# Three more blocks of tile 0 normalised by VectorE, ScalarE centring the last tile, and new instruction orders on every engine

### Which function is being tuned?

```python
def mixer(x):                      # attention-like part: a diagonal recurrence
    delta = softplus(x @ Wdelta + bdelta)
    cum = clip(cumsum(delta * -softplus(A)), -20, 20)
    B = delta * (x @ Wb + bb)
    h = exp(cum) * cumsum(B * exp(-shifted(cum)))
    return h @ Wc + bc + x @ Wd + bd

def ffn(x):                        # channel mixer, x_prev is x one step earlier in time
    xr = mu_r * x + (1 - mu_r) * x_prev
    xk = mu_k * x + (1 - mu_k) * x_prev
    return sigmoid(xr @ W_r.T) * (square(relu(xk @ W_k.T)) @ W_v.T)

x = x + LN(mixer(LN(x)))           # x is (2, 4096, 512) float32, LN without weights
x = x + LN(ffn(LN(x)))
```

### What does the change do?

In tile 0 block 2 is normalised by VectorE too (blocks 1 and 3 were already), and GpSimd stops at the inverse deviation for blocks 1 to 3, leaving out the two products that make ScalarE's bias. For the last tile VectorE writes only the negated mean, and ScalarE subtracts it from the block. The lists of TensorE, ScalarE, VectorE, GpSimd and the DMA queue are reordered in first, loop and last.

```diff
@@ constants @@
+        ON_DVE = (1, 2, 3)
+        def scales_left_out(n):
+            return len(ON_DVE) if not isinstance(n, int) else sum(tb < n for tb in ON_DVE)
@@ GpSimd, ln1_scales, t == 0 @@
-                    scales(0, tb, 1, tb + 1, tb)
+                    if tb in ON_DVE:
+                        inverse_std(0, slice(tb, tb + 1), tb + 1, tb)
+                    else:
+                        scales(0, tb, 1, tb + 1, tb)
@@ VectorE, first @@
                 xn_first_block(1)
-                weight_lo(0, 0)
-                a_negative()
+                xn_first_block(2)
                 xT_lo_block(0, 0)
                 xn_first_block(3)
                 xT_lo_block(0, 1)
-                mix_col0(0, 0, 0)
+                weight_lo(0, 0)
                 xT_lo_block(0, 2)
                 xT_lo_block(0, 3)
...
@@ GpSimd, first @@
                 weight_lo(6, 0)
-                weight_lo(6, 1)
                 weight_lo(7, 0)
                 weight_lo(7, 1)
+                att_scale(0, 0)
+                weight_lo(6, 1)
                 weight_lo(8, 1)
-                att_scale(0, 0)
+                weight_lo(8, 2)
@@ ScalarE, first, tile 1 to tile 0's k_product @@
                 mix_round(0, 0, 0)
                 mix_round(0, 0, 1)
+                decay(1)
+                mix_round(0, 0, 2)
+                scale_prev(0, 1, 0)
+                mix_round(0, 0, 3)
                 xn_block(2, 0, 0)
-                mix_round(0, 0, 2)
-                mix_round(0, 0, 3)
-                scale_prev(0, 1, 0)
                 xn_block(2, 0, 1)
-                decay(1)
@@ ScalarE, loop @@
                 mix_round(u, 0, 2)
+                mix_round(u, 0, 3)
+                scale_prev(u, 1, 0)
                 xn_block(t + 1, 1 - par, 0)
-                mix_round(u, 0, 3)
                 xn_block(t + 1, 1 - par, 1)
...
@@ VectorE, loop @@
-                att_stats(t, par, 1)
+                mix(u, 1, 3)
                 mix_lo_part(u, 1, 0)
                 mix_lo_part(u, 1, 1)
+                att_sum(t, par, j, 2)
                 mix_lo_part(u, 1, 2)
                 mix_lo_part(u, 1, 3)
...
@@ TensorE, loop @@
                 k_product(u, 2)
+                k_product(u, 3)
                 att_h(t, 0)
                 att_h(t, 1)
-                k_product(u, 3)
@@ the last tile @@
-            def centre_last(tb):
+            def mean_last(tb):                                   # VectorE
                 dve.wait_ge(mvd[3], 4 * NT - 3 + tb)
-                v.tensor_scalar(gated(NT - 1, tb), gated(NT - 1, tb), mv[:, 3, tb, 0:1], None, ALU.subtract).then_inc(centred, 1)
+                v.tensor_scalar(nmr[:, 3, tb:tb + 1], mv[:, 3, tb, 0:1], -1.0, None, ALU.mult).then_inc(nm[3], 1)
+            def centre_last(tb):                                 # ScalarE
+                act.wait_ge(nm[3], 2 * NT - 1 + tb)
+                nc.scalar.activation(gated(NT - 1, tb), gated(NT - 1, tb), ACT.Identity,
+                                     bias=nmr[:, 3, tb:tb + 1]).then_inc(centred, 1)
@@ VectorE, last @@
                 y_add_last(1)
+                gate_half(0)
                 gate_stats(u, 2)
-                gate_half(0)
-                centre_last(2)
+                gate_half_stats(0)
                 gate_half(1)
-                gate_half_stats(0)
+                mean_last(2)
                 gate_half_stats(1)
                 gate_halves_joined()
+                mean_last(3)
                 y_add_last(2)
-                centre_last(3)
                 y_add_last(3)
```

More of the change, by code:

```diff
@@ L244, in first @@
                 load_block(0)
+                load_vectors()
                 load_block(1)
                 load_block(2)
-                load_vectors()
                 load_block(3)
                 load_weight(0)
+                load_weight(3)
                 load_weight(1)
                 load_weight(2)
+                load_weight(4)
                 load_x(1, 0)
-                load_weight(3)
+                load_weight(7)
+                load_weight(6)
                 load_weight(8)
-                load_weight(6)
-                load_weight(4)
                 load_weight(5)
-                load_weight(7)
                 load(0, 0, 0)
@@ L430, in first @@
                 att_h(0, 2)
+                t1(1, 1)
                 t1(1, 2)
@@ L435, in first @@
                 proj_z(1)
-                att_x(1, 2)
+                proj_b(1)
                 att_x(1, 3)
@@ L439, in first @@
                 t2(0, 1)
-                att_x(1, 0)
+                att_x(1, 1)
                 t2(0, 2)
                 t2(0, 3)
-                proj_b(1)
-                att_x(1, 1)
+                att_x(1, 0)
+                att_x(1, 2)
                 k_product(0, 0)
@@ L490, in last @@
                 att_x(NT - 1, 0)
+                proj_b(NT - 1)
                 att_x(NT - 1, 1)
-                proj_b(NT - 1)
+                att_x(NT - 1, 2)
                 k_product(NT - 2, 0)
@@ L495, in last @@
                 k_product(NT - 2, 2)
-                k_product(NT - 2, 3)
                 att_h(NT - 1, 0)
                 att_h(NT - 1, 1)
-                att_x(NT - 1, 2)
+                k_product(NT - 2, 3)
                 att_h(NT - 1, 2)
                 att_x(NT - 1, 3)
+                att_h(NT - 1, 3)
                 r_product(NT - 2, 0)
-                att_h(NT - 1, 3)
                 r_product(NT - 2, 1)
                 r_product(NT - 2, 2)
+                r_product(NT - 2, 3)
                 t2(NT - 1, 0)
-                r_product(NT - 2, 3)
                 t2(NT - 1, 1)
@@ L641, in first @@
                 load_exp_log()
+                a_softplus()
                 xn_block(0, 0, 0)
-                a_softplus()
+                xT_hi_block(0, 0)
+                xT_hi_block(0, 1)
                 weight_hi(0, 0)
-                xT_hi_block(0, 0)
-                xn_block(0, 0, 2)
-                xT_hi_block(0, 1)
                 xT_hi_block(0, 2)
                 xT_hi_block(0, 3)
+                weight_hi(1, 0)
                 weight_hi(2, 0)
                 weight_hi(2, 1)
-                weight_hi(1, 0)
                 weight_hi(2, 2)
+                weight_hi(3, 0)
                 weight_hi(2, 3)
                 softplus_exp_log(0)
-                weight_hi(8, 0)
+                weight_hi(7, 0)
                 xn_block(1, 1, 0)
-                weight_hi(3, 0)
-                weight_hi(8, 1)
                 xn_block(1, 1, 1)
+                weight_hi(7, 1)
                 weight_hi(6, 0)
                 decay(0)
-                weight_hi(7, 0)
-                weight_hi(7, 1)
+                weight_hi(8, 0)
                 xT_hi_block(1, 0)
                 weight_hi(7, 2)
-                weight_hi(6, 1)
                 xn_block(1, 1, 2)
                 xT_hi_block(1, 1)
-                weight_hi(6, 2)
+                weight_hi(8, 1)
+                xT_hi_block(1, 2)
+                xn_block(1, 1, 3)
+                xT_hi_block(1, 3)
+                weight_hi(6, 1)
                 weight_hi(8, 2)
-                xn_block(1, 1, 3)
-                xT_hi_block(1, 2)
-                xT_hi_block(1, 3)
                 weight_hi(8, 3)
                 softplus_exp_log(1)
+                weight_hi(6, 2)
                 x1n_block(0, 0, 0)
@@ L702, in first @@
                 k_hi(0, 0)
+                weight_hi(7, 3)
+                k_relu(0, 1)
+                scale_prev(0, 1, 1)
+                scale_prev(0, 1, 2)
                 k_square(0, 0)
-                weight_hi(7, 3)
-                scale_prev(0, 1, 2)
-                k_relu(0, 1)
+                k_hi(0, 1)
+                k_square(0, 1)
                 scale_prev(0, 1, 3)
-                k_hi(0, 1)
                 k_relu(0, 2)
-                k_square(0, 1)
                 k_hi(0, 2)
@@ L715, in first @@
                 mix_round(0, 1, 2)
+                k_hi(0, 3)
                 mix_round(0, 1, 3)
@@ L742, in step @@
                 scale_prev(u, 0, 2)
+                scale_prev(u, 0, 3)
                 mix_round(u, 0, 0)
-                scale_prev(u, 0, 3)
                 mix_round(u, 0, 1)
                 mix_round(u, 0, 2)
+                mix_round(u, 0, 3)
+                scale_prev(u, 1, 0)
                 xn_block(t + 1, 1 - par, 0)
-                mix_round(u, 0, 3)
                 xn_block(t + 1, 1 - par, 1)
+                xn_block(t + 1, 1 - par, 2)
+                xn_block(t + 1, 1 - par, 3)
                 u4_block(t - 2, 3)
-                scale_prev(u, 1, 0)
-                xn_block(t + 1, 1 - par, 2)
+                k_relu(u, 0)
                 decay(t)
-                k_relu(u, 0)
+                k_hi(u, 0)
+                k_relu(u, 1)
                 scale_prev(u, 1, 1)
-                k_hi(u, 0)
                 k_square(u, 0)
-                xn_block(t + 1, 1 - par, 3)
```

(190 more changed lines are left out.)

72 lines of the change are left out of this document (32 added, 40 removed).

### What did one profiled run look like?

The page is one execution under the profiler, slowest core; times in us unless marked ns, Lnnn a source line. Parts: engine busy times, 40 slices in busy tenths (PEclk is TensorE's granted clock), DMA queues, the critical chain, the costliest instruction groups (busy, mean ns, idle before and its releaser), DMA issues.

```text
span 877.2 us, 12299 instructions
## 1 busy us (share of the span) xinstructions
PE 865.6 (99%) x3751; PEld 697.6 (80%) x3751; DVE 785.1 (90%) x1419; ACT 537.4 (61%) x869; POOL 309.3 (35%) x479
## 2 busy tenths in 40 slices
PE   9999999999999999999999999999999999999997
PEld 6777878888888888888888888888888888887885
DVE  7999998989989899998999989899898989979675
ACT  5586565747656576564756647586465756647562
POOL 4652415225251333414235242343414335131214
PEclk9999999999999999999999999999999999999999
DMA  9014344233343324344233343334344233431002
GB/s 343 7 47 97 48 97 97 72 87 64 71 90 87 87 65 96 48 96 96 59 89 68 74 93 75 90 75 96 48 91 89 67 87 48 97 49 48 1 1 96
DMA packets 254999, 68.74 MB, mean 78 GB/s; under 512 B 237440, under 2 KB 237440, under 8 KB 254464
## 3 DMA queue, kind: packets, MB, share of 16 engines
q1 hardware_dynamic: 254976, 68.46, 34.1%
HBM read 22.29 MB, written 16.78 MB: 45 GB/s over the span
## 4 chain that ended last, share of the span: by engine, by line
PE 85%; DVE 6%; POOL 3%; SPq 2%; DVEq 1%; issue 1%; ACT 1%; DMA 1%; POOLq 0%
PE av L288 13%; PE av L290 13%; PE av L289 13%; PE kr L288 13%; PE kr L289 13%; PE kr L290 13%; PE bb L289 1%; PE bb L288 1%; PE zb L288 1%; PE bb L290 1%; PE zb L289 1%; PE zb L290 1%; SPq L195 1%; DVEq L881 1%; SPq L219 1%
## 5 line engine op out<-in xcount | busy, mean ns | idle before, releaser
L1384 POOL TENSOR_TENSOR smalls<-smalls 128x2 f32<-128x2 f32 (+2 forms) x118 | 46.7, 396 | 426.9 <-DVE smalls L882 425.9
L880 DVE BATCH_NORM_STATS2 smalls<-x 128x6 f32<-128x512 f32 x192 | 129.2, 673 | 3.8 <-DMA x<-in_x_dram 2.6
L1439 POOL TENSOR_TENSOR x<-x,sig 128x512 f32<-128x512 f32 x60 | 83.5, 1404 | 105.4 <-ACT sig L558 105.3
L1386 POOL TENSOR_TENSOR smalls<-smalls 128x2 f32<-128x2 f32 (+2 forms) x118 | 108.2, 917 | 9.2
L558 ACT ACTIVATE sig<-sig,smalls 128x512 f32<-128x512 f32 x60 | 47.1, 806 | 100.6 <-POOL smalls L1395 100.6
L288 PE MATMUL kr<-mix_hi,wk_hi 128*128 128x512 f32 x256 | 101.1, 395 | 1.5 <-DVE mix_lo L986 1.5
L288 PE MATMUL av<-wv_hi,ka_hi 128*128 128x512 f32 (+1 forms) x260 | 102.0, 392 | 0.0
L289 PE MATMUL av<-wv_lo,ka_hi 128*128 128x512 f32 (+1 forms) x260 | 101.8, 392 | 0.0
L290 PE MATMUL av<-wv_hi,ka_lo 128*128 128x512 f32 (+1 forms) x260 | 101.8, 392 | 0.0
L288 PE MATMUL av<-wd_hi,xT_hi 128*128 128x512 f32 x256 | 101.2, 395 | 0.0
L289 PE MATMUL av<-wd_lo,xT_hi 128*128 128x512 f32 x256 | 101.1, 395 | 0.0
(11 more groups left out here) (138 smaller groups left out, 1930.6 us busy)
## 6 DMA issues: line engine op xcount, KB each, us to landing
x<-in_x_dram SPq DMA_DIRECT2D x15, 1024.0 KB, 5.1
out_dram<-x SPq DMA_DIRECT2D x15, 1024.0 KB, 4.3
xTs<-xn SPq DMA_DIRECT2D x224, 64.0 KB, 2.3
x1T<-x1n SPq DMA_DIRECT2D x224, 64.0 KB, 2.3
x<-in_x_dram SPq DMA_DIRECT2D x4, 256.0 KB, 3.2
x<-in_w_d_dram SPq DMA_DIRECT2D x1, 1024.0 KB, 7.5
xTs<-in_w_v_dram SPq DMA_DIRECT2D x1, 1024.0 KB, 11.9
x<-in_w_k_dram SPq DMA_DIRECT2D x1, 1024.0 KB, 13.8
```

The lines of the kernel that those rows point to most:

```text
L880: v.bn_stats(stats[:, kind, tb % 2, :], in_ap).then_inc(bn[kind], 1)
L1384: g.tensor_tensor(vare[:, kind, s], mv[:, kind, s, 1], epsilon[:, 0:blocks], ALU.add).then_inc(ve[kind], 1)
L1386: g.tensor_tensor(rstd[:, kind, s], vare[:, kind, s], mhalf[:, 0:blocks], ALU.pow).then_inc(rs[kind], 1)
L1439: g.tensor_tensor(x1[:, par, tb, :], x1[:, par, tb, :], sig[:, tb, :], ALU.add).then_inc(y_done, 1)
```

### What were the times without the change?

| | |
|---|---|
| time, median of 3 runs | 879.64 us (879.26 to 879.83) |
| the profiled execution's own time | 878.96 us |
| its span in the trace | 877.2 us |
| TensorE matmul busy | 865.6 us (99%) |
| VectorE, ScalarE, GpSimd busy | 785.1 us (90%), 537.4 us (61%), 309.3 us (35%) |
| TensorE's first real product starts, last one ends | 12.57 us, about 870.7 us |

### Did it help?

The kernel now needs 2.4% more time.

| | before | after |
|---|---|---|
| median | 879.58 us (6 runs) | 900.28 us (899.53 to 902.21, 6 runs) |
| ratio, with its 95% interval | | 1.0241 (1.0230 to 1.0252) |
| span of the profiled execution | 877.2 us | 900.4 us |

A forecast was written before the change was run, and what follows sets the result against it. TensorE was taken as the bound, busy 865.6 of 877.2 us. Gains of 0.1 + 1.4 + 0.3 + 0.2 = 2.0 us, less 0.2 us for new waits, gave 1.8 us: 877.8 us; no range but an adverse case of 882.0 us.

The forecast's parts named there:

- In the loop it idles 0.3 us in 635: In the loop: TensorE idles only 0.3 us in 635, so the new order wins almost nothing.
- 0.2 us of loss for new waits: Whole kernel: 0.2 us of the 2.0 us won may be given back to new waits.
- The way to the other side: Loop: VectorE's new order delivers mix_lo or h_lo 0.3 us late in 14 tiles, losing 4.2 us: 882.0 us; no chance given.
- Before 60 us: TensorE's stalls before 60 us: k_product(0, 0) waits less for mix_lo, about 1.4 us; smaller gaps may give 0.3 us.
- smaller gaps: Before 60 us: att_scale(0, 0) and gaps at t2, h_lo and proj_z(1) may give 0.3 us more.
- Lead-in: Before TensorE's first product, at about 12.5 us, which still waits for the last xT_lo: 0 to 0.2 us won.
- Tail: The 6.5 us at the end: statistics of half 0 ahead of gate_half(1) save perhaps 0.2 us.
- The sum outside the loop: Start, stalls before 60 us and end of the kernel: 0.1 + 1.4 + 0.3 + 0.2 = 2.0 us won.

### Why was the prediction wrong?

**Main cause.** The loss is in the loop. In ScalarE's loop the first sigmoid of the channel mixer was put behind the first cast of the next tile's transposed input (xT_hi_block). That cast waits for 16 transfers, and the third r_product on TensorE waits for the sigmoid. In one tile the cast came 1.2 us behind the end of the first r_product, the table load and the sigmoid added 1.9 us, and TensorE stood 1.01 us. It stood so in each of the 13 tiles of the loop, 14.5 us in all; from start to start of its passes these waits cost about 16.6 of the 25.5 us that the loop lost in the profiles. Putting the sigmoid back ahead of the cast recovered 13.5 of 20.7 us (886.82 us), and the exchange alone, made in the kernel before, cost 35.9 us (915.50 us).

The second contributor is the last scaling of the gated output (u4_block(t - 2, 3)), put behind four normalisations (the xn blocks). It made the 1 MB store go out 0.5 us ahead of the transfers instead of 6.6, and their issue took 12.27 instead of 10.75 us, so it feeds the same wait. It also made the first relu late, for which TensorE waited 3.2 us in 12 tiles, and 5.2 us with the sigmoid back in its place. Moving it ahead alone recovered 16.2 us (884.07 us) and took both waits off the list, and both moves together recovered no more than that (883.91 us).

The rows show an engine standing at one wait while ready work lies behind it: of the 4.59 us that ScalarE did nothing ahead of the cast, the sigmoid's input was there for the last 1.2 us. The Trainium skill (Perfetto Trace Analysis, section Tensor Engine Instruction (MATMUL, LD_WEIGHTS)) says that ScalarE, VectorE and GpSimd are strictly first in, first out; the trace agrees with these 1.2 us. The Trainium skill (DMA: Bandwidth & Descriptors, section Issuing engines are not separate DMA queues) says that DMAs started by the scalar, sync or GpSimd engine run on the same 16 DMA engines and interleave; that fits the 12.27 us with the store 0.5 us ahead, against 10.75 us with the store 6.6 us ahead.

**Step by step.**

- "In the loop it idles 0.3 us in 635, so the new loop order wins almost nothing there." This is the step that failed. It is right about the win, but a stretch with no idle time to win is where a new order can only lose, and the sum had 0.2 us of loss for new waits in the whole kernel. The loop lost 25.5 us in the profiles (1.75 us in each of 12 tiles and 4.5 us in the last).
- The way to the other side looked at VectorE alone, because it is 92% busy: mix_lo or h_lo 0.3 us late in each tile, 882.0 us. (It counted 14 tiles; the loop has 13.) The busy share misled. The wait came from ScalarE, 61% busy, whose order was what changed against a transfer. The profile before had the warning in it: sigmoid and cast were 1.5 us apart (445.82 and 447.30 us), the cast waiting 0.88 us for xTs.
- Before 60 us, 1.4 us from TensorE's wait for mix_lo and 0.3 us from smaller gaps: the mechanism held. With every engine's loop as before and the rest as changed, the third slice of k_product(0, 0) starts at 56.26 instead of 57.77 us, 1.5 us sooner and without a wait; 0.2 us of waiting is left at the second slice. From TensorE's first product to that of tile 2 it took 78.1 instead of 80.5 us, 2.4 us less, so the two terms were too small by about 0.7 us.
- Lead-in, 0 to 0.2 us won: wrong in sign in the profile after. VectorE waited 1.22 us for block 1 of x, whose load now goes out behind the vectors, and TensorE's first product started at 13.40 instead of 12.57 us. VectorE normalises one block of tile 0 more than before (block 2), not three as the title says. In the profiles of the other kernels with this first part the first product started between 12.70 and 15.49 us, so the size of this term isn't settled.
- Tail, 0.2 us won: it was 0.7 to 0.8 us (95.6 against 94.9 and 94.8 us from tile 15's first product to the end). The last mean and variance and the last add are 1.7 us apart, 1.9 before. Most of the gain lies ahead of these rows, where before k_product of the last tiles waited 0.30 us for mix_lo.
- The sum outside the loop, 2.0 us: measured 3.4 us by the medians and 2.8 us by the profiles, with everything kept but the loops (876.17 us). The steps before 60 us and in the tail won more than forecast, the lead-in lost; the loop reversed the result.

**The dearest tile.** Tile 14, the last of the loop, needed 57.4 us after, 2.7 more than the other tiles. TensorE's wait for the sigmoid was 2.11 us there, and behind it the granted clock fell. Windows of TensorE (us, busy, count, granted clock, DMA share, GB/s):

```profile
786.00:787.00 1.00, 0.00 (x0) 1.00 0.00 0
787.00:790.40 3.40, 3.37 (x9) 0.55 0.00 0
790.40:794.00 3.60, 3.60 (x16) 0.95 0.00 0
```

Nine passes came 0.43 instead of 0.23 us apart, about 1.8 us. That is near the lower of the engine's two levels (1.2 of 2.4 GHz).

**What stays open.** With both moves on ScalarE made, 7.7 us are left against the new kernel with the loops of before (883.91 and 876.17 us), 0.6 us a tile. In that trace they are pauses of 0.1 to 0.4 us ahead of products that need h_lo, mix_lo and the first relu. Which of the other moves makes them was not settled: the one that I tried, moving VectorE's transpose of xn back behind the state, made the kernel 21.4 us slower because the transfers then started later.

### What carries over to other kernels?

When an order is changed on an engine that isn't the busiest, look for every step that waits for a DMA and list what now stands behind it; the price is when the transfer lands, plus the steps up to the one that the bounding engine needs, less the slack that this one had. Price a loop that has no idle time by what each exchanged pair can delay, times the number of rounds, and not by the idle time that it could save. Orders of several engines are tuned against each other: one list, or one line, taken from another schedule can cost more than the whole schedule, as 35.9 and 21.4 us for a single line show here.

### What did the runs show of the hardware?

- The granted clock didn't follow the length of a stall alone. It fell to 0.55 behind the stall of 2.11 us in the kernel after. In the kernel before with the exchange it was 0.64 in the 4 us from 243, behind a stall of 2.60 us, and 1.00 in the 4 us from 467, behind one of 2.59 us.
- Each of the 16 transfers of 64 KB took the queue 0.63 us and landed 2.3 us after its issue (medians); with a 1 MB store just ahead the longest issue was 1.43 us and the longest landing 4.7 us.
- GpSimd's product of 128 x 4 numbers took 2.85 us at 432.00 in the kernel after, beside VectorE's mix_lo steps, and 0.73 us at 421.43 in the kernel before, beside its mixf steps. For 128 x 2 numbers it took 0.19 us at 461.54 after. The xn blocks at 435.28 waited for the step right behind the 2.85 us.
